# Local attention of a two-layer feed-forward block: the last window's probabilities turned in halves, the outputs turned in a row ahead of the output weights

## The chip, the cores and the metric

The kernel runs on all 8 cores of one Trainium2 chip, each core on its own stretch of tokens of one of two sequences; the cores exchange nothing. The metric is the device time of one execution in microseconds (us), that of the slowest core. A core has a matrix engine (TensorE, PE in the rows; its weight loads are PEld), a vector engine (VectorE, DVE), a scalar engine (ScalarE, ACT), GpSimd (POOL) and SyncE (SP, which issues the transfers). Matrix results land in PSUM, which has 8 banks of 512 float32 columns on 128 partitions.

## The reference, cut to what matters

The program computes `x + ffn(cond(x))`. `cond` is a hyperbolic attention block that the change does not touch. `ffn` is two layers of this form, on a sequence of 512 tokens of width 128 (8 heads of 64, windows of 64 tokens):

```python
def local_attention(q, k, v):
    # blocks of 64 queries; each sees its own block of keys and the one before
    bk, bv = (look_around(bk), look_around(bv))
    sim = jnp.einsum('bhwid,bhwjd->bhwij', bq, bk)
    sim = jnp.where(mask, -jnp.finfo(sim.dtype).max, sim)
    attn = jax.nn.softmax(sim, axis=-1)
    return jnp.einsum('bhwij,bhwjd->bhwid', attn, bv)

def _layer(x, wqkv, qs, ksc, wo, lg, lb, w1, b1, w2, b2):
    q, k, v = jnp.split(shift_token(x) @ wqkv, 3, axis=-1)
    q, k = rotary_xpos(l2norm(q) * qs, l2norm(k) * ksc)
    o = local_attention(q, k, v)
    x = x + o @ wo
    h = shift_token(x)                    # second half of the features comes from the token before
    h = (h - mean) / jnp.sqrt(var + 1e-05) * lg + lb
    a, g = jnp.split(h @ w1 + b1, 2, axis=-1)
    return x + (a * gelu(g)) @ w2 + b2
```

## The kernel before, in words

Each core holds two tiles of 128 tokens (tile 0 and tile 1, `TQ = 2`), so with the halo it computes three windows of 64 queries (`NW = 3`, numbered 0 to 2). Window 0 belongs to tile 0, windows 1 and 2 to tile 1. In layer 1 only the last 32 queries of window 0 are still needed; their path has its own functions (`few_...`). `PAIRS = 4` pairs of heads are handled as four 128x128 squares of probabilities per window.

Every engine has an instruction stream written out by hand and waits on counting semaphores (`q[...]`). An engine runs its stream in the order in which it is written, so the lists of calls at the ends of the blocks are the schedule. The change is in one stage of each layer, from the turned probabilities to the normalised features:

- ScalarE takes the exponentials of a window's scores, four of 128x128 each (L932, `window_exp`).
- TensorE turns the four squares into one PSUM bank (L691, `window_transpose`; `W_PT` names the bank of each window).
- The turned squares are copied from PSUM to the tile `pT_loc`: windows 0 and 1 by VectorE (L1381, 128x512 each; in layer 1 the few rows of window 0 at L1370, 32x256), window 2 by ScalarE (L944, 128x512).
- TensorE multiplies them with the values (L703, `window_values`; 8 products that show as 16 instructions; the last column sums the probabilities).
- VectorE normalises: a reciprocal (L1386) and a product into `o_loc` (L1387).
- TensorE turns the two squares of the output (L711, `window_out`; L682 in layer 1's `few_out`), and ScalarE copies them to `oT_loc` (L953, L948).
- TensorE multiplies with `wo` (L719, `tile_out`: tile 0 needs window 0, tile 1 needs windows 1 and 2).
- VectorE adds the residual (L1394, `add_attention`), TensorE shifts the second half of the features by a token (L727 and L729, `shifted`), VectorE takes the moments (L1399 to L1413; the wait for `shifted` is ahead of L1404), GpSimd raises the variance to the power -0.5 (L377), VectorE centres and scales (L1417).

VectorE does all of that for tile 0, from `add_attention(l, 0)` to `centre_and_scale(l, 0)`, before it begins `add_attention(l, 1)`. TensorE's order for whole windows in this stage is: transposes of windows 0 and 1, values 0, transposes 2, values 1, out 0, values 2, out 1, `tile_out(0)`, out 2, `shifted(0)`, `tile_out(1)`, then two dummy products (`stay_awake`, L386, which only keep the engine busy), `shifted(1)`, four more of them, and the feed-forward. No transfer is issued in this stage; SyncE's queue and GpSimd's stream are as they were.

Of the kernel before, what the change touches and what calls it, by code (L numbers as in the profile page):

```python
# [11 lines left out]
ACT = mybir.ActivationFunctionType  # L12
AXX = mybir.AxisListType.X

P = 128
CORES_PER_BATCH = 4
WARM = 14
WIN = 64
# [42 lines left out]
def adaln_ffn_kernel(nc, x, ada_pack, eye_pack, pre_pack, post_pack, local_pack, layer_pack, out):  # L61
# [6 lines left out]
    LD, LH = LOCAL_DIM, LOCAL_HEADS  # L68
# [3 lines left out]
    NW = WINDOWS  # L72
# [13 lines left out]
    with ExitStack() as ctx:  # L86
# [3 lines left out]
        bank = ctx.enter_context(nc.psum_tensor("bank", [P, 8, 512], F32))  # L90

        def bk(i, n=512, at=0):
            return bank[:, i, at:at + n]
# [15 lines left out]
        eye_f = parts["eye"]  # L109
# [94 lines left out]
        v_loc = sb("v_loc", [P, NW, LH, LD + 1])  # L204
# [6 lines left out]
        p_loc = sb("p_loc", [P, NW, PAIRS, P])  # L211
        pT_loc = sb("pT_loc", [P, NW, PAIRS, P])
# [7 lines left out]
        qT_mm kT_mm qT_act qT_dve kT_act kT_dve scores_mm probs_s pv_mm oraw_s oturn_mm otok_s oT_mm oT_s wo_mm asq_s gated_s tanh_in tanh_s a_s  # L220
        h2_s h2T_mm h2T_act h2T_dve fold_mm fold_s b1rep_s fixed_mm fixed_s ff_mm x_s rope_s
        lT_mm lT_act lT_dve lk_mm lq_mm lv_mm lksq_s lqsq_s lkterms_s lqterms_s lkrot_s lqrot_s lkn_mm lqn_mm lklog_s lqlog_s lkguess_s lqguess_s lkinv_s lqinv2_s lkb_mm lkeys_s lpick_mm lqinv_s lv_s lvmid_s
        ls_mm lmax_s lp_s lpT_mm lpT_act lpT_dve lpv_mm lo_s loT_mm loT_s lwo_mm lx1_s lsh_mm lhn_s lhT_mm lhT_act lhT_dve lg_mm la_mm lgate_s lff_s lf2_mm""".split()
        q = {n: ctx.enter_context(nc.semaphore(n)) for n in names}


# [9 lines left out]
        L_K, L_Q = (0, 1), (2, 3)  # L236
        L_V, L_KB = 0, (4, 5, 6, 7)
        L_KN, L_QN, L_QI = (4, 256), (1, 0), (1, 256)
        W_S, W_PT, W_PV, W_OT = ((2, 3), (4, 5), (6, 7)), (0, 1, 2), (3, 4, 6), (0, 1, 2)
        W_WO = (W_OT[0], W_OT[2])  # L240
        F_GATE, F_HID, F_UP, F_OUT, F_HT = (3, 0), (4, 1), (6, 2), (6, 2), (5, 7)

# [137 lines left out]
        def _(pe):  # L380
# [305 lines left out]
            def window_transpose(l, j):  # L686
                if j == 0:
                    pe.wait_ge(q["lv_s"], (l + 1) * TQ)
                for r in range(PAIRS):
                    pe.wait_ge(q["lp_s"], exps_up_to(l, j, r))  # L690
                    last = tr(bank[:, W_PT[j], r * P:(r + 1) * P], p_loc[:, j, r, :], eye_f)  # L691
                last.then_inc(q["lpT_mm"], 1)

            def window_values(l, j):
                if j == 1:
                    pe.wait_ge(q["lvmid_s"], (l + 1) * TQ)
                if j < 2:
                    pe.wait_ge(q["lpT_dve"], l * 2 + j + 1)
                else:
                    pe.wait_ge(q["lpT_act"], l + 1)  # L700
                for r in range(PAIRS):
                    for a in range(2):
                        last = mm(bank[WIN * a:WIN * a + WIN, W_PV[j], r * (LD + 1):(r + 1) * (LD + 1)],  # L703
                                  pT_loc[:, j, r, WIN * a:WIN * a + WIN], v_loc[:, j, 2 * r + a, :],
                                  start=True, stop=True, skip_group_check=True)
                last.then_inc(q["lpv_mm"], 1)

            def window_out(l, j):
                pe.wait_ge(q["lo_s"], l * NW + j + 1)
                for r in range(2):  # L710
                    last = tr(bank[:, W_OT[j], r * P:(r + 1) * P],  # L711
                              o_loc[:, j, 2 * r:2 * r + 2, :].rearrange("p r d -> p (r d)"), eye_f)
                last.then_inc(q["loT_mm"], 1)

            def tile_out(l, t):

                pe.wait_ge(q["loT_s"], l * NW + 2 * t + 1)
                for c in range(4):
                    last = mm(bk(W_WO[t], P, 3 * P), oT_loc[:, t, c // 2, c % 2, :], wo[l][:, c, :],  # L719
                              start=(c == 0), stop=(c == 3), skip_group_check=True)  # L720
                last.then_inc(q["lwo_mm"], 1)
# [32 lines left out]
            for l in range(DEPTH):  # L754
                tokens_T(l, 0)
                tokens_T(l, 1)
                for g in range(FOURS):
                    keys(l, g)
                for g in range(FOURS):
                    queries(l, g)  # L760
                key_norms(l)
                values(l, 0)
                query_norms(l)
                key_scales(l)
                if whole(l, 0):
                    window_mask(l, 0)
                    values(l, 1)
                    window_scores(l, 0)
                    query_scales(l)
                    window_mask(l, 1)  # L770
                    window_scores(l, 1)
                else:
                    few_mask(l)
                    values(l, 1)
                    few_scores(l)
                    window_mask(l, 1)
                    window_scores(l, 1)
                    query_scales(l)
                window_mask(l, 2)
                window_scores(l, 2)  # L780
                if whole(l, 0):
                    window_transpose(l, 0)
                    window_transpose(l, 1)
                    window_values(l, 0)
                    window_transpose(l, 2)
                    window_values(l, 1)
                    window_out(l, 0)
                else:
                    few_transpose(l)
                    window_transpose(l, 1)  # L790
                    few_values(l)
                    window_transpose(l, 2)
                    window_values(l, 1)
                    few_out(l)
                window_values(l, 2)
                window_out(l, 1)
                tile_out(l, 0)
                window_out(l, 2)
                shifted(l, 0)
                tile_out(l, 1)  # L800
                stay_awake(F_GATE[0], 2)
                shifted(l, 1)
                stay_awake(F_GATE[0], 4)
                norm_T(l, 0)
                up(l, 0, F_GATE, HID, "lg_mm")
                norm_T(l, 1)
                up(l, 0, F_HID, 0, "la_mm")
                up(l, 1, F_GATE, HID, "lg_mm")
                up(l, 1, F_HID, 0, "la_mm")
                down(l, 0)  # L810
                down(l, 1)

        @block.scalar
        def _(act):
# [124 lines left out]
                    ac(few_probs[:, g, :], bk(W_S[0][0], FEW, g * FEW), ACT.Exp, bias=less_logit[:, 0, g:g + 1],  # L939
                       scale=q_inv[:, g:g + 1]).then_inc(q["lp_s"], 1)  # L940

            def window_probs_T(l, j):
                act.wait_ge(q["lpT_mm"], l * NW + j + 1)
                ac(pT_loc[:, j, :, :].rearrange("p r c -> p (r c)"), bk(W_PT[j]), ACT.Copy).then_inc(q["lpT_act"], 1)  # L944

            def few_out_T(l):
                act.wait_ge(q["loT_mm"], l * NW + 1)
# [21 lines left out]
            for l in range(DEPTH):  # L969
                act.wait_ge(q["lT_mm"], l * TQ + 1)  # L970
                ac(hs_T[:, KEYS[l].start:P], bk(L_HS[0], P)[:, KEYS[l].start:P], ACT.Copy).then_inc(q["lT_act"], 1)
                nc.scalar.preload_act_table_set("natural_log_exp_and_others")
                for g in (1, 0):
                    key_squares(l, g)
                for g in range(FOURS):
                    query_squares(l, g)
                guess(l, 0)
                values(l, 0)
                guess(l, 1)
                values(l, 1)  # L980
                if whole(l, 0):
                    window_exp(l, 0)
                else:
                    few_exp(l)
                window_exp(l, 1)
                window_exp(l, 2)
                window_probs_T(l, 2)
                if whole(l, 0):
                    window_out_T(l, 0)
                else:  # L990
                    few_out_T(l)
                window_out_T(l, 1)
                window_out_T(l, 2)
                nc.scalar.preload_act_table(ACT.Gelu)
                norm_T(l, 0)
                gate(l, 0)
                gate(l, 1)

        @block.vector
        def _(dve):  # L1000
# [365 lines left out]
                v.tensor_tensor(less_logit[:, 0, 0:2], less_max[:, 0, 0:2], q_inv[:, 0:2], ALU.mult).then_inc(q["lmax_s"], 1)  # L1366

            def few_probs_turned(l):
                dve.wait_ge(q["lpT_mm"], l * NW + 1)
                v.tensor_copy(few_probs_T[P - FEW:P, :, :].rearrange("p g c -> p (g c)"), bk(W_PT[0], 2 * P)[P - FEW:P]).then_inc(q["lpT_dve"], 1)  # L1370

            def few_normalise(l):
# [4 lines left out]
                                ALU.mult).then_inc(q["lo_s"], 1)  # L1377

            def window_probs_T(l, j):
                dve.wait_ge(q["lpT_mm"], l * NW + j + 1)  # L1380
                v.tensor_copy(pT_loc[:, j, :, :].rearrange("p r c -> p (r c)"), bk(W_PT[j])).then_inc(q["lpT_dve"], 1)  # L1381

            def window_normalise(l, j):
                dve.wait_ge(q["lpv_mm"], l * NW + j + 1)
# [60 lines left out]
            for l in range(DEPTH):  # L1445
# [19 lines left out]
                if whole(l, 0):  # L1465
                    window_probs_T(l, 0)
                    window_probs_T(l, 1)
                    window_normalise(l, 0)
                else:
                    few_probs_turned(l)  # L1470
                    window_probs_T(l, 1)
                    few_normalise(l)
                window_normalise(l, 1)
                window_normalise(l, 2)
# [138 lines left out]
```

## Time and profile before

| what | us |
|---|---|
| median of 3 runs (136.59 to 146.48) | 136.65 |
| the profiled execution | 136.81 |
| its span, first to last instruction, slowest core (core 2) | 135.0 |
| busy in that span: TensorE | 121.2 (90%) |
| busy: VectorE | 78.2 (58%) |
| busy: ScalarE | 63.3 (47%) |
| busy: GpSimd | 37.8 (28%) |

The rows of this case come from the profiled execution. Its time is 1.8 us more than its span, which is start and end around the instructions. A good part of TensorE's busy time is the dummy products (39.3 us in 158 instructions). The ends of matrix instructions are modelled, so distances between starts say more than durations.

### The profile page before, as it was taken

Reading aid. Unit: us, or ns where it says so; the run is one execution under the profiler, and the core shown is the slowest. Engines: PE = TensorE matmul, PEld = TensorE weight load, DVE = VectorE, ACT = ScalarE, POOL = GpSimd, SP = SyncE. Lnnn points to the kernel's source line nnn. Section 1 sums busy time; section 2 is a strip of 40 time slices with the busy share of each in tenths; the row PEclk is TensorE's granted clock in tenths of the full one; section 3 lists DMA queues with packets and bytes.
Section 4 is the critical chain, followed back from the end, with each engine's and each line's share of the span. In section 5 each row is a group of like instructions: output and inputs, shape, how many; then the busy total and the mean of one; then the engine's idle time right before and its main releaser. Section 6 shows DMA issues by size and latency. Waiting matters only on the chain.

```text
span 135.0 us, 2937 instructions; the slowest of 8 cores (131.6 to 135.0 us)
## 1 busy us (share of the span) xinstructions
PE 121.2 (90%) x1141; PEld 71.7 (53%) x1141; DVE 78.2 (58%) x317; ACT 63.3 (47%) x132; POOL 37.8 (28%) x62
## 2 busy tenths in 40 slices
PE   6975999989999978999989698999889899999793
PEld 2331867444233444344634385668568765688382
DVE  1566446797012245786366579776555487755572
ACT  3011329478999871410024464295523572665140
POOL 8453042379900001122122038400110086000200
PEclk9999559999999999999999999999999999999999
DMA  2799999300000000000000000000000000000001
GB/s 58 167 282 276 321 335 343 141 5 0 0 0 5 2 0 5 0 0 0 2 0 0 0 5 0 7 0 5 0 0 0 0 5 0 7 0 0 5 0 39
DMA packets 1886, 6.80 MB, mean 50 GB/s; under 512 B 208, under 2 KB 1104, under 8 KB 1488
## 3 DMA queue, kind: packets, MB, share of 16 engines
q1 hardware_dynamic: 1872, 6.62, 15.9%
q8 instruction: 9, 0.15, 0.5%
q14 instruction: 5, 0.04, 0.1%
HBM read 6.48 MB, written 0.13 MB: 49 GB/s over the span
## 4 chain that ended last, share of the span: by engine, by line
PE 57%; DVE 26%; POOL 4%; issue 4%; ACT 4%; DMA 3%; SPq 1%; DVEq 0%; ACTq 0%; POOLq 0%
PE bank L386 10%; PE bank L475 7%; PE bank L741 4%; PE bank L462 4%; PE bank L409 4%; POOL sml L311 4%; DMA x_in<-in_x 3%; PE bank L554 3%; DVE room L1331 3%; PE bank L749 2%; PE bank L703 2%; PE bank L639 2%; PE bank L691 2%; DVE room L1324 2%; DVE less_max L1358 1%
## 5 line engine op out<-in xcount | busy, mean ns | idle before, releaser
L386 PE MATMUL bank<-warm 128*128 128x512 f16 x158 | 39.3, 400 | 1.7 <-DVE tiny_col L1094 1.0
L386 PEld LDWEIGHTS bank<-warm 128*128 128x128 f16 x158 | 15.7, 103 | 20.8 <-issue 3.9
L311 POOL TENSOR_TENSOR sml<-sml,half_powers 128x4 f32<-128x4 f32 (+1 forms) x9 | 7.9, 875 | 39.7 <-DVE sml L1230 18.8
L881 ACT ACTIVATE room<-bank 128x1024 f32<-128x1024 f32 (+1 forms) x20 | 15.8, 865 | 1.3 <-PE bank L462 1.1
L475 PE MATMUL bank<-room,v_aug 128*32 128x256 f32 (+1 forms) x160 | 10.9, 348 | 0.0
L377 POOL TENSOR_TENSOR sml<-sml,half_powers 128x1 f32<-128x1 f32 x4 | 2.2, 554 | 24.5 <-DVE sml L1413 24.5
L366 POOL TENSOR_TENSOR room<-room 128x512 f32<-128x512 f32 (+1 forms) x4 | 4.6, 1140 | 15.9 <-DVE room L1324 15.9
L932 ACT ACTIVATE p_loc<-bank,less_logit,q_inv 128x128 f32<-128x128 f32 x20 | 7.2, 469 | 1.9 <-DVE less_logit L1360 1.7
L1204 DVE COPY o_raw<-bank 128x256 f32<-128x256 f32 (+1 forms) x5 | 1.9, 372 | 8.7 <-PE bank L475 8.6
L462 PE MATMUL bank<-q_pad,k_T 64*128 64x512 f16 (+1 forms) x40 | 6.8, 343 | 0.0
L1324 DVE TENSOR_TENSOR room<-bank,rope_k 128x1024 f32<-128x1024 f32 (+1 forms) x4 | 4.4, 1092 | 3.0 <-PE bank L554 2.4
L462 PEld LDWEIGHTS bank<-q_pad,k_T 64*128 64x128 f16 x40 | 1.9, 92 | 6.9 <-ACT room L881 3.7
L639 PE MATMUL bank<-k_loc,q_loc 32*64 32x128 f32 x160 | 5.5, 274 | 0.0
L409 PE MATMUL bank<-pack_pre,hT 128*128 128x384 f32 (+1 forms) x8 | 5.0, 774 | 0.6 <-DVE hT L1114 0.6
L639 PEld LDWEIGHTS bank<-k_loc,q_loc 32*64 32x64 f32 x160 | 4.3, 131 | 1.6 <-issue 0.8
L820 ACT ACTIVATE sml<-sml,ones_col 128x4 f32<-128x4 f32 (+1 forms) x2 | 0.6, 297 | 9.7 <-DVE sml L1076 9.7
L475 PEld LDWEIGHTS bank<-room,v_aug 128*32 128x32 f32 x160 | 3.2, 108 | 3.3 <-issue 2.0
L691 PE MATMUL bank<-pack_eye,p_loc 128*128 128x128 f32 x20 | 4.3, 303 | 0.2
L922 ACT ACTIVATE v_loc<-bank 128x512 f32<-128x512 f32 x4 | 2.4, 599 | 4.2 <-PE bank L571 4.2
L369 POOL TENSOR_TENSOR q_loc<-room 128x384 f32<-128x384 f32 (+1 forms) x4 | 3.7, 934 | 1.1 <-DVE room L1331 1.1
L1358 DVE TENSOR_REDUCE less_max<-bank 128x4 f32<-128x512 f32 x5 | 3.4, 688 | 0.7 <-PE bank L639 0.6
L348 POOL TENSOR_SCALAR rope_k<-pack_local 128x256 f32<-128x256 f32 x8 | 3.8, 489 | 0.0
(261 smaller groups left out, 244.6 us busy)
## 6 DMA issues: line engine op xcount, KB each, us to landing
pack_layer<-in_layer SPq DMA_DIRECT2D x1, 1625.0 KB, 17.1
pack<-in_layer SPq DMA_DIRECT2D x1, 1625.0 KB, 21.0
pack_local<-in_local SPq DMA_DIRECT2D x1, 1028.0 KB, 13.7
pack_post<-in_post SPq DMA_DIRECT2D x1, 706.0 KB, 9.3
pack_pre<-in_pre SPq DMA_DIRECT2D x1, 640.0 KB, 7.4
pack_ada<-in_ada SPq DMA_DIRECT2D x1, 387.5 KB, 5.4
x_in<-in_x SPq DMA_DIRECT2D x4, 64.0 KB, 3.3
out<-x_layer SPq DMA_DIRECT2D x2, 64.0 KB, 1.5
```

The costliest lines, as they stand in the source:

```text
L311: pool_v.tensor_tensor(y, a, exponent.to_broadcast([P, *like]), ALU.pow).then_inc(q["root_s"], 1)
L386: mm(bk(spare), warm[:, :], warm[:, :].unsqueeze(1).to_broadcast([P, 4, P]), start=True, stop=True)
L409: mm(bk(QKV[t], n), hT[:, t * P:(t + 1) * P], w_kvq[:, 0:n], start=True, stop=True).then_inc(q["qkv_mm"], 1)
L462: last = mm(bk(2 * (n % 2) + hp, 2 * width), k_T[two, g, kt * P:(kt + 1) * P], q_pad[two, g, 2 * hp:2 * hp + 2, first:first + width], star ...
L475: last = mm(bank[32 * j:32 * j + 32, 4 + u % 2, 0:width], v_aug[:, kt, 4 * g + j, :], probs[:, n % 3, j // 2, (j % 2) * width:(j % 2 + 1) ...
L639: last = mm(bank[WIN * a:WIN * a + WIN, W_S[j][h // 2], g * P:(g + 1) * P], q_loc[dims, g, i, j * WIN:(j + 1) * WIN], k_loc[dims, g, i, j ...
L691: last = tr(bank[:, W_PT[j], r * P:(r + 1) * P], p_loc[:, j, r, :], eye_f)
L741: last = mm(bank[0:cn, to[t], c * P + cols.start:c * P + cols.stop], w1[l][:, at + c0:at + c0 + cn], hT[:, t * P + cols.start:t * P + cols ...
L881: ac(probs[:, n % 3, :, 0:width], bank[:, 2 * (n % 2):2 * (n % 2) + 2, 0:width], ACT.Exp, scale=2.0 ** (-2 * EXP_SCALE_BITS) / math.sqrt(H ...
L932: ac(to[:, r], S, ACT.Exp, bias=less_logit[:, j, r:r + 1], scale=q_inv[:, j * PAIRS + r:j * PAIRS + r + 1]).then_inc(q["lp_s"], 1)
L1324: v.tensor_tensor(k_terms[:, g, :, :, KEYS[l]], x, rope_l[l][1][:, :, :, KEYS[l]], ALU.mult).then_inc(q["lkterms_s"], 1)
L1358: link(v.tensor_reduce(less_max[:, j, :].rearrange("p (g b) -> p b g", b=2), scores_of(j), AXX, ALU.max, negate=True))
```

## The change

The bank of window 2's turned probabilities becomes two banks, 2 and 5, each with two of the four squares. TensorE counts each half (`llast_mm`). VectorE copies the first half and ScalarE the second, 128x256 each, where ScalarE copied all 128x512 before. The values of window 2 follow in two halves that wait for the one and the other copy. TensorE's order becomes: transposes 2, values 1, values 2, then the outputs of the three windows turned in a row, then `tile_out(0)` and `tile_out(1)`, and only then `shifted(0)`. On VectorE the new half copy stands ahead of the normalisation of window 0. Semaphore counts of `lpT_mm` change with it.

```diff
-        W_S, W_PT, W_PV, W_OT = ((2, 3), (4, 5), (6, 7)), (0, 1, 2), (3, 4, 6), (0, 1, 2)
+        W_S, W_PT, W_PV, W_OT = ((2, 3), (4, 5), (6, 7)), (0, 1, (2, 5)), (3, 4, 6), (0, 1, 2)
...
+            def last_transpose(l, half):
+                for r in (2 * half, 2 * half + 1):
+                    pe.wait_ge(q["lp_s"], exps_up_to(l, 2, r))
+                    last = tr(bk(W_PT[2][half], P, r % 2 * P), p_loc[:, 2, r, :], eye_f)
+                last.then_inc(q["llast_mm"], 1)
+
+            def last_values(l, half):
+                pe.wait_ge(q[("llast_dve", "llast_act")[half]], l + 1)
+                for r in (2 * half, 2 * half + 1):
+                    for a in range(2):
+                        last = mm(bank[WIN * a:WIN * a + WIN, W_PV[2], r * (LD + 1):(r + 1) * (LD + 1)],
+                                  pT_loc[:, 2, r, WIN * a:WIN * a + WIN], v_loc[:, 2, 2 * r + a, :],
+                                  start=True, stop=True, skip_group_check=True)
+                if half:
+                    last.then_inc(q["lpv_mm"], 1)
...
                     window_values(l, 0)
-                    window_transpose(l, 2)
-                    window_values(l, 1)
-                    window_out(l, 0)
                 else:
                     few_transpose(l)
                     window_transpose(l, 1)
                     few_values(l)
-                    window_transpose(l, 2)
-                    window_values(l, 1)
+                last_transpose(l, 0)
+                last_transpose(l, 1)
+                window_values(l, 1)
+                last_values(l, 0)
+                last_values(l, 1)
+                if whole(l, 0):
+                    window_out(l, 0)
+                else:
                     few_out(l)
-                window_values(l, 2)
                 window_out(l, 1)
+                window_out(l, 2)
                 tile_out(l, 0)
-                window_out(l, 2)
+                tile_out(l, 1)
                 shifted(l, 0)
-                tile_out(l, 1)
                 stay_awake(F_GATE[0], 2)
                 shifted(l, 1)
...
-            def window_probs_T(l, j):
-                act.wait_ge(q["lpT_mm"], l * NW + j + 1)
-                ac(pT_loc[:, j, :, :].rearrange("p r c -> p (r c)"), bk(W_PT[j]), ACT.Copy).then_inc(q["lpT_act"], 1)
+            def last_probs_T(l):
+                act.wait_ge(q["llast_mm"], 2 * l + 2)
+                ac(pT_loc[:, 2, 2:4, :].rearrange("p r c -> p (r c)"), bk(W_PT[2][1], 2 * P), ACT.Copy).then_inc(q["llast_act"], 1)
...
+            def last_probs_T(l):
+                dve.wait_ge(q["llast_mm"], 2 * l + 1)
+                v.tensor_copy(pT_loc[:, 2, 0:2, :].rearrange("p r c -> p (r c)"), bk(W_PT[2][0], 2 * P)).then_inc(q["llast_dve"], 1)
...
                     window_probs_T(l, 1)
+                    last_probs_T(l)
                     window_normalise(l, 0)
                 else:
                     few_probs_turned(l)
                     window_probs_T(l, 1)
+                    last_probs_T(l)
                     few_normalise(l)
```

## Rows read from the trace of the kernel before

**Rows 1.** Span and granted TensorE clock of single cores

```profile
core 0: 131.6 us, clock 1.000
...
core 2: 135.0 us, clock 0.975
```

**Rows 2.** Chain that ended last, layer 0: start us, us, what

```profile
95.05 0.30 DVE x_between L1394
...
96.60 0.57 POOL sml L377
...
97.55 0.21 DVE x_between L1394
```

**Rows 3.** TensorE's timeline, layer 0: start, us, engine, line, tiles

```profile
91.42 0.73 PE L691 MATMUL bank<-pack_eye,p_loc 128*128 128x128 f32 x4
92.08 0.69 PE L703 MATMUL bank<-v_loc,pT_loc 128*64 128x65 f32 x16
92.69 0.44 PE L711 MATMUL bank<-pack_eye,o_loc 128*128 128x128 f32 x2
93.06 0.69 PE L703 MATMUL bank<-v_loc,pT_loc 128*64 128x65 f32 x16
93.68 0.44 PE L711 MATMUL bank<-pack_eye,o_loc 128*128 128x128 f32 x2
93.95 1.06 PE L719 MATMUL bank<-pack_layer,oT_loc 128*128 128x128 f32 x8
94.84 0.38 PE L711 MATMUL bank<-pack_eye,o_loc 128*128 128x128 f32 x2
95.39 0.43 PE L727 MATMUL bank<-x_between,pack_local 128*128 128x64 f32 x2 [0.16 <-DVE x_between L1394]
95.70 1.16 PE L719 MATMUL bank<-pack_layer,oT_loc 128*128 128x128 f32 x8
96.69 0.59 PE L386 MATMUL bank<-warm 128*128 128x512 f16 x2
97.79 0.43 PE L727 MATMUL bank<-x_between,pack_local 128*128 128x64 f32 x2 [0.51 <-DVE x_between L1394]
98.07 0.39 PE L729 MATMUL bank<-x_between,pack_local 128*128 128x64 f32 x2
```

**Rows 4.** VectorE's timeline, layer 0

```profile
90.06 1.42 DVE L1381 COPY pT_loc<-bank 128x512 f32<-128x512 f32 x2
...
92.81 0.18 DVE L1386 RECIPROCAL o_den<-bank 128x4 f32<-128x4 f32 x1 [0.63 <-PE bank L703]
93.03 0.42 DVE L1387 TENSOR_TENSOR o_loc<-bank,o_den 128x256 f32<-128x256 f32 x1
```

**Rows 5.** ScalarE's timeline, layer 0

```profile
92.18 0.60 ACT L944 ACTIVATE pT_loc<-bank 128x512 f32<-128x512 f32 x1 [0.42 <-PE bank L691]
93.17 0.39 ACT L953 ACTIVATE oT_loc<-bank 128x256 f32<-128x256 f32 x1 [0.39 <-PE bank L711]
```

**Rows 6.** Layer 1, VectorE's timeline: the half-width copy on 32 partitions

```profile
117.58 0.43 DVE L1370 COPY few_probs_T<-bank 32x256 f32<-32x256 f32 x1
```

**Rows 7.** Layer 1, the same points of TensorE's timeline

```profile
120.54 0.66 PE L682 MATMUL bank<-pack_eye,o_loc 64*128 64x64 f32 x4
121.13 0.69 PE L703 MATMUL bank<-v_loc,pT_loc 128*64 128x65 f32 x16
...
123.46 0.43 PE L727 MATMUL bank<-x_between,pack_local 128*128 128x64 f32 x2 [0.16 <-DVE x_between L1394]
123.77 1.16 PE L719 MATMUL bank<-pack,oT_loc 128*128 128x128 f32 x8
```

**Rows 8.** Busy time in stretches: PE, PEld, DVE, ACT, POOL; granted clock; DMA

```profile
6.80:13.60 6.80, 4.10 (x18) 1.96 (x17) 4.29 (x21) 1.02 (x4) 2.82 (x5) 0.99 0.95 278
13.60:20.40 6.80, 6.80 (x18) 5.11 (x19) 3.09 (x9) 1.97 (x6) 1.67 (x2) 0.51 1.01 339
...
92.00:98.80 6.80, 6.13 (x66) 4.76 (x66) 3.77 (x18) 3.04 (x5) 0.56 (x1) 1.00 0.01 2
```

More of the change, by code:

```diff
@@ L222, in adaln_ffn_kernel @@
         lT_mm lT_act lT_dve lk_mm lq_mm lv_mm lksq_s lqsq_s lkterms_s lqterms_s lkrot_s lqrot_s lkn_mm lqn_mm lklog_s lqlog_s lkguess_s lqguess_s lkinv_s lqinv2_s lkb_mm lkeys_s lpick_mm lqinv_s lv_s lvmid_s
-        ls_mm lmax_s lp_s lpT_mm lpT_act lpT_dve lpv_mm lo_s loT_mm loT_s lwo_mm lx1_s lsh_mm lhn_s lhT_mm lhT_act lhT_dve lg_mm la_mm lgate_s lff_s lf2_mm""".split()
+        ls_mm lmax_s lp_s lpT_mm lpT_dve llast_mm llast_act llast_dve lpv_mm lo_s loT_mm loT_s lwo_mm lx1_s lsh_mm lhn_s lhT_mm lhT_act lhT_dve lg_mm la_mm lgate_s lff_s lf2_mm""".split()
         q = {n: ctx.enter_context(nc.semaphore(n)) for n in names}
@@ L696, in window_values @@
                     pe.wait_ge(q["lvmid_s"], (l + 1) * TQ)
[L697 to L700, printed above, removed]
+                pe.wait_ge(q["lpT_dve"], l * 2 + j + 1)
                 for r in range(PAIRS):
@@ L986, in _ @@
                 window_exp(l, 2)
-                window_probs_T(l, 2)
+                last_probs_T(l)
                 if whole(l, 0):
@@ L1368, in few_probs_turned @@
             def few_probs_turned(l):
-                dve.wait_ge(q["lpT_mm"], l * NW + 1)
+                dve.wait_ge(q["lpT_mm"], l * 2 + 1)
                 v.tensor_copy(few_probs_T[P - FEW:P, :, :].rearrange("p g c -> p (g c)"), bk(W_PT[0], 2 * P)[P - FEW:P]).then_inc(q["lpT_dve"], 1)
@@ L1379, in window_probs_T @@
             def window_probs_T(l, j):
-                dve.wait_ge(q["lpT_mm"], l * NW + j + 1)
+                dve.wait_ge(q["lpT_mm"], l * 2 + j + 1)
                 v.tensor_copy(pT_loc[:, j, :, :].rearrange("p r c -> p (r c)"), bk(W_PT[j])).then_inc(q["lpT_dve"], 1)
+            def last_probs_T(l):
+                dve.wait_ge(q["llast_mm"], 2 * l + 1)
+                v.tensor_copy(pT_loc[:, 2, 0:2, :].rearrange("p r c -> p (r c)"), bk(W_PT[2][0], 2 * P)).then_inc(q["llast_dve"], 1)
             def window_normalise(l, j):
@@ L1471, in _ @@
                     window_probs_T(l, 1)
+                    last_probs_T(l)
                     few_normalise(l)
```

## Prediction, on record before the changed kernel was run

> **What bounds the kernel now.** I read the spans of the cores first, then the chain that ended last, then the timelines of TensorE, VectorE and ScalarE in the stage that the change touches, and last the busy time by stretches. Core 2 is the slowest with 135.0 us; core 0, whose clock never fell, needs 131.6 [rows 1]. What happens before the first layer is not touched, so this difference stays out of the sum.
>
> In the stage itself TensorE's queue sets the pace. From the transposes of window 2 at 91.42 to the first product with `wo` at 93.95 the starts follow each other without a wait on another engine: transposes 2, values 1, out 0, values 2, out 1, `tile_out(0)`, out 2 [rows 3]. Then the pace goes over to a relay on tile 0: VectorE adds the residual at 95.05, TensorE shifts at 95.39, GpSimd takes the power at 96.60, VectorE centres, and only behind that, at 97.55, comes the residual of tile 1 [rows 2]. So what matters is when `shifted(0)` starts. `tile_out(1)` at 95.70 runs in the shadow of that relay: VectorE isn't ready for its result for more than a microsecond [rows 2, 3]. Layer 1 has the same shape, with `shifted(0)` at 123.46 and `tile_out(1)` at 123.77 [rows 7].
>
> **The half copies.** Removed is ScalarE's copy of 128x512, 0.60 us. It ran from 92.18 to 92.78 while TensorE was at values 1 and out 0, and values 2 began at 93.06 [rows 3, 5]: it held up nothing, so its removal by itself is worth 0. Added are two copies of 128x256. ScalarE's is priced by its other copy of that size, 0.39 [rows 5]. VectorE's is not in the trace with 128 partitions: from below half of a whole copy's 0.71 (1.42 for two), 0.35; from above the whole 0.71 [rows 4]. I take the 0.43 of the copy with the same 256 columns on 32 partitions [rows 6], the nearest form.
>
> Two of the four transposes are through at about 91.42 + 0.44 = 91.86, by the duration of the other pairs [rows 3]; VectorE is free of its whole copies at 90.06 + 1.42 = 91.48 [rows 4]. So its half copy runs from 91.90 to 92.33 and ScalarE's from 92.18 to 92.57. The values that wait for them come up on TensorE at 92.69 (first half) and 93.00 (second half): values 1 starts at 92.08 as before and takes 0.61 from start to next start, half of a window's 0.62 is 0.31 [rows 3]. Neither new wait should hold TensorE. Its queue was not stopped at these points before, so there is nothing to gain there either; what changes is only that values 2 starts 0.37 earlier, because out 0 no longer stands ahead of it.
>
> **VectorE's order.** The half copy now stands ahead of three normalisations, each 0.64 (a reciprocal at 92.81, the product from 93.03 to 93.45) [rows 4]. Back to back without any overlap they end at 92.33 + 3 x 0.64 = 94.25. If the last one waits only for values 2, it ends at 92.69 + 0.69 + 0.04 + 0.64 = 94.06. I take 94.09, as successive VectorE instructions overlap a little, and another 0.04 until TensorE sees it: 94.13. (If the half copy costs the whole 0.71, this is up to 0.28 later.)
>
> **TensorE's order, layer 0.** After: values 2 from 92.69 to 93.31; out 0, out 1 and out 2 at 0.27 each (93.68 to 93.95) [rows 3], so at 93.31, 93.58 and from 93.85 on; out 2 waits for the normalisation until 94.13. `tile_out(0)` follows at 94.40, where it was at 93.95. It needs ScalarE's copy of out 0, which ends at about 93.31 + 0.44 + 0.04 + 0.39 = 94.18: in time. `tile_out(1)` comes 0.89 later (93.95 to 94.84) at 95.29; ScalarE's copy of out 2 ends at 94.13 + 0.44 + 0.04 + 0.39 = 95.00, in time as well. `shifted(0)` stands behind all of it, another 0.89 later, at 96.18, where it was at 95.39. VectorE's residual would have been there already at 94.40 + 1.10 + 0.30 = 95.80 (1.10 from 93.95 to 95.05) [rows 2, 3]. So 0.79 later; the pair of shifts then starts without a wait and takes 0.39 instead of 0.43 to 0.45 (97.79 against 98.07) [rows 3], 0.05 back. Layer 0 loses 0.74, call it 0.7. In parts: 0.89 for `tile_out(1)` that leaves the shadow, 0.27 for out 2, some 0.28 for the wait on the third normalisation, less 0.65: the way from `tile_out(0)` to `shifted(0)` was 1.44 (93.95 to 95.39), of which 0.55 lay behind the 0.89 of the products, and out 0 takes 0.27 instead of 0.37.
>
> **Layer 1.** The same with the few rows: out 0 started at 120.54 and the next group at 121.13, 0.59 [rows 7]. Now values 2 is at 120.54, `few_out` at 121.16, out 1 at 121.75, out 2 at 122.02, `tile_out(0)` at 122.29, `tile_out(1)` at 123.18, `shifted(0)` at 124.07, with the wait for the normalisation perhaps 0.03 more. It was at 123.46: 0.61 to 0.64 later, less 0.05, so 0.6. VectorE is behind by about one half copy here as well, but `few_out`'s longer time covers it.
>
> **What follows.** Nothing downstream takes this back. The residual of tile 1 stands behind the centring of tile 0 on VectorE, and `shifted(1)` and everything of the feed-forward stand behind that; they move by the same amount. That `tile_out(1)` is done 0.4 earlier is worth 0, since VectorE does not come to it sooner. The dummy products fill a wait that only grows. ScalarE's earlier end brings nothing as it then waits for the normalised features.
>
> **Sum.** 136.81 for the profiled execution (135.0 of span and 1.8 around it) + 0.7 + 0.6 = 138.1. The profiled execution was 0.16 above the median of the runs, so 138.0 as a median: 1.0% slower, inside the 2% that a measurement of this kernel can tell from no change.
>
> **The clock.** TensorE waits more: before `shifted(1)` it sat idle for 0.51 [rows 3], which becomes about 0.5 + 0.7 + 0.3 = 1.5, as the dummy products now start behind `shifted(0)` directly, and there is the 0.28 ahead of out 2. In this execution the granted clock fell once, to 0.51 (the lower of its levels, 1.2 of 2.4 GHz) from 13.6 to 20.4 us, after a stretch in which TensorE was busy for 4.10 of 6.80 us; in the stage here it is busy for 6.13 of 6.80 and the clock is full [rows 8]. No row shows how it answers to 1.3 us more of waiting. I take no fall, since the clock stayed full through the waits that this stage has already. The Trainium skill (TensorE: Matmul & The Clock Gate, "HAM oscillation — how this bites in real kernels") says that waits between bursts of matmuls can set the array back to half rate, so that the next burst starts slow; the trace agrees in that one place, and by this rule the stage would come out as in the second rival.
>
> **Rivals.**
> 1. *Tile 1 sets the end, and the time falls.* If what follows were governed by tile 1's product with `wo`, an earlier `tile_out(1)` would be a gain: 95.70 to 95.29 and 123.77 to 123.18, together 1.0, so 136.65 - 1.0 = 135.7. It decides from the point where VectorE is free for tile 1's residual before `tile_out(1)` has ended. For it: `tile_out(1)` is the last product. Against it: VectorE takes up that residual at 97.55 right behind tile 0's centring, about 0.7 us after `tile_out(1)` is through (95.70 + 1.16) [rows 2, 3]. Chance 0.05.
> 2. *The clock falls in the stage.* Price: one fall is what core 2 has over core 0, 135.0 - 131.6 = 3.4 [rows 1], so 138.0 + 3.4 = 141.4. For it is the added waiting and the fall that the trace shows once; against it that the clock stayed full in this stage through every wait of the kernel before [rows 8]. Chance 0.06.
> 3. *The new waits cost.* The half copy at 0.71 delays the third normalisation by 0.28 in each layer, and each of the two new waits on TensorE opens a gap as long as the 0.16 ahead of `shifted(0)` [rows 3]: 0.56 + 0.64 = 1.2 more, 139.2. The copies' chance to be that dear is small as a copy of 256 columns took 0.43. Chance 0.12.
> 4. *The wait for the third normalisation vanishes* (copy at 0.35, more overlap on VectorE). Then out 2 goes at 93.85, but `tile_out(0)` still waits until 94.22 for ScalarE: 0.2 less in layer 0 and next to nothing in layer 1, 137.8. Chance 0.10.
>
> **How the numbers follow.** The forecast itself, 138.0, has 0.67, with 137.6 to 138.5 around it. The range from 136.9 to 139.2 takes in the third and fourth rival and some unexplained gain; rivals 1 and 2 and some of the tails stay outside, under 2 in 10. Faster by over 2% (under 133.9) has no case that reaches it: 0.02. Slower by over 2% (over 139.4) is the second rival and the tail of the third: 0.09. Within 2%: 0.89.
>
> **What would show it.** Right: in layer 0 `shifted(0)` starts near 96.2 on the old clock of the trace, directly behind `tile_out(1)` and without a wait for VectorE; values 2 starts directly behind values 1; out 2 waits 0.2 to 0.3 for VectorE; the idle time ahead of `shifted(1)` is near 1.5; the stretch from transposes 2 to GpSimd's power is longer by 0.7 in layer 0 and by 0.6 in layer 1, all stretches else are as long as before. Wrong: values 2 waits for a copy, `tile_out` waits for ScalarE, the residual of tile 1 starts before the centring of tile 0 would have allowed, or the clock of the stage is under 1.00.

## The result, and the profile after

The changed kernel takes 140.6 to 141.0 us where the kernel before takes 136.7: a ratio of 1.030, 95% interval 1.026 to 1.034. It is slower by 3%, against the 1.0% of the forecast (138.0) and outside its range (136.9 to 139.2). It lies next to the second rival, 141.4, which had 0.06.

One remark for all times below: in part of the executions of most kernels here, the one before included, some cores are granted 0.81 of the full clock from about 79 us on, or less (three of six executions of the changed kernel took 153.3 us that way), so distances within a stage are read on cores without that, and an experiment that had too few executions without it gives no time.

The spans of the changed kernel, to hold against [rows 1]:

```profile
core 0: 136.3 us, clock 0.975
...
core 2: 138.9 us, clock 0.951
...
core 7: 138.5 us, clock 0.951
```

Core 0's clock never fell in the kernel before and it took 131.6; now it has a fall to half rate and takes 4.7 more. Core 2 had one fall, ahead of the layers, and now has two, 3.9 more. (The stage itself starts 0.4 later on core 0 and 0.4 earlier on core 2, which is the difference between the two.) TensorE's timeline of the changed kernel on core 2 in layer 0, to hold against [rows 3]; the line numbers have moved: L708 is the transposes of window 2, L700 values 1, L715 values 2, L724 the outputs, L732 `tile_out`, L740 `shifted`:

```profile
91.00 0.74 PE L708 MATMUL bank<-pack_eye,p_loc 128*128 128x128 f32 x4
91.67 0.69 PE L700 MATMUL bank<-v_loc,pT_loc 128*64 128x65 f32 x16
92.19 0.64 PE L715 MATMUL bank<-v_loc,pT_loc 128*64 128x65 f32 x16
92.75 1.33 PE L724 MATMUL bank<-pack_eye,o_loc 128*128 128x128 f32 x6
93.92 1.95 PE L732 MATMUL bank<-pack_layer,oT_loc 128*128 128x128 f32 x16
95.71 0.33 PE L740 MATMUL bank<-x_between,pack_local 128*128 128x64 f32 x2
95.88 0.59 PE L386 MATMUL bank<-warm 128*128 128x512 f16 x2
98.01 0.43 PE L740 MATMUL bank<-x_between,pack_local 128*128 128x64 f32 x2 [1.54 <-DVE x_between L1413]
```

Transposes 2 start 0.42 earlier on this clock than before (91.00 against 91.42), so the forecast's points are shifted by that: `shifted(0)` was forecast for 95.76 and came at 95.71, `tile_out(0)` for 93.98 and came at 93.92, the wait ahead of `shifted(1)` for about 1.5 and was 1.54. From transposes 2 to `shifted(0)` it is 4.71 instead of 3.97, and to `shifted(1)` 7.01 instead of 6.37. VectorE's half copy and its last product, against [rows 4, 6], and out 2, which waits for it, from the chain that ended last:

```profile
91.48 0.42 DVE L1400 COPY pT_loc<-bank 128x256 f32<-128x256 f32 x1 [0.41 <-PE bank L708]
...
93.17 0.42 DVE L1406 TENSOR_TENSOR o_loc<-bank,o_den 128x256 f32<-128x256 f32 x1
```

```profile
93.65 0.44 PE bank L724 x2
```

The half copy took 0.42 (forecast 0.43), and out 2 started at 93.65 (forecast 93.71 on this clock). The schedule of layer 0 came out nearly as worked out, then. What did not is the clock. Busy time by stretches, changed kernel, first core 0 (layer 0), then core 2 (layer 1); the columns are those of [rows 8]:

```profile
91.20:98.00 6.80, 4.76 (x34) 3.57 (x33) 3.27 (x17) 2.23 (x4) 1.12 (x2) 0.98 0.00 0
98.00:104.80 6.80, 6.80 (x34) 6.18 (x34) 2.43 (x9) 1.59 (x6) 0.00 (x0) 0.52 0.00 0
```

```profile
125.30:128.70 3.40, 1.63 (x9) 0.93 (x9) 1.71 (x11) 0.26 (x1) 1.03 (x2) 1.00 0.02 5
...
129.50:136.00 6.50, 6.50 (x32) 5.68 (x33) 2.80 (x11) 1.51 (x6) 0.00 (x0) 0.51 0.00 0
```

On core 0 the clock is at its lower level (0.52, 1.2 of 2.4 GHz) over the feed-forward of layer 0, on core 2 over that of layer 1, in each case just after the stretch with the long wait. All eight cores of this execution have such a fall, each in one of the two layers only, though the wait is 1.53 to 1.54 in both; none had one in the kernel before. A fall is likely here, not certain: in the execution of 140.97 us two cores have a mean clock of 1.000 and took 133.4 us. The price shows in the chain, in the products of the feed-forward; first core 2, where layer 0 ran at the full clock, then core 0, where it did not:

```profile
101.06 2.10 PE bank L754 x18
103.16 1.68 PE bank L762 x12
```

```profile
99.06 3.70 PE bank L754 x18
102.76 2.51 PE bank L762 x12
```

From `shifted(1)` of layer 0 to the first product of layer 1 it is 6.75 us without a fall and 9.7 with one; from `shifted(1)` of layer 1 to the end of the span 9.14 and 12.13. A fall costs 3.0 us. The slowest cores, 2, 6 and 7, are those with a whole fall ahead of the layers and one in a layer.

### The profile page after: what moved, and what is told of

Read it like the earlier page. It is cut to its first block, busy times and chain, and to the rows that moved or that the text cites. A ratio compares the mean times of both kernels' runs of the same rounds, so it can differ in the third digit from the quotient of the medians.

```text
span 138.9 us, 2939 instructions; the slowest of 8 cores (136.3 to 138.9 us)
## 1 busy us (share of the span) xinstructions
PE 123.4 (89%) x1141; PEld 73.8 (53%) x1141; DVE 78.7 (57%) x319; ACT 62.9 (45%) x132; POOL 37.7 (27%) x62
## 4 chain that ended last, share of the span: by engine, by line
PE 57%; DVE 26%; POOL 4%; issue 4%; ACT 4%; DMA 2%; SPq 1%; DVEq 0%; ACTq 0%; POOLq 0%
PE bank L386 10%; PE bank L475 7%; PE bank L754 6%; PE bank L462 4%; PE bank L409 3%; POOL sml L311 3%; PE bank L762 3%; PE bank L732 3%; PE bank L554 3%; PE bank L639 2%; DMA x_in<-in_x 2%; DVE room L1346 2%; DVE o_loc L1406 2%; DVE less_max L1373 1%; PE bank L571 1%
## 5 line engine op out<-in xcount | busy, mean ns | idle before, releaser
L754 PE MATMUL bank<-hT,pack 128*128 128x32 f32 (+3 forms) x24 | 5.2, 397 | 0.5 <-ACT hT L973 0.5
L754 PEld LDWEIGHTS bank<-hT,pack 128*128 128x128 f32 (+1 forms) x24 | 4.9, 306 | 0.8 <-ACT hT L973 0.8
L740 PE MATMUL bank<-x_between,pack_local 128*128 128x64 f32 x8 | 1.5, 274 | 3.1 <-DVE x_between L1413 3.1
```

The source lines that it names most:

```text
L754: last = mm(bank[0:cn, to[t], c * P + cols.start:c * P + cols.stop], w1[l][:, at + c0:at + c0 + cn], hT[:, t * P + cols.start:t * P + cols ...
```

## The experiments

The theory to test: the new order costs 1.3 us, as worked out, and the rest is one fall of the clock in a layer, brought by TensorE's longer wait ahead of `shifted(1)`. The main rival: the order costs all of it and the clock is a bystander. This table comes from the traces of all runs: the distance from the first transpose of window 2 to the first product of `shifted(1)` in each layer (median of the cores of the profiled execution that have none of the 0.81; they lie within 0.03 of each other), the sum of the two layers against the kernel before, and how many cores of the profiled executions had a fall to half rate in a layer.

| kernel | layer 0 | layer 1 | sum | cores that fell |
|---|---|---|---|---|
| before | 6.38 | 6.51 | | 0 of 8 |
| changed | 7.01 | 7.21 | +1.33 | 8 of 8 |
| changed, 8 dummies (two runs) | 7.00 | 7.21 | +1.32 | 0 of 16 |
| changed, 5 dummies | 7.00 | 7.21 | +1.32 | 1 of 8 |
| before, all 6 dummies out | 6.37 | 6.51 | 0 | 8 of 8 |
| before, 2 dummies out | 6.38 | 6.51 | 0 | 1 of 8 |
| halves alone | 6.60 | 6.94 | +0.65 | 0 of 8 |
| order alone | 7.20 | 7.17 | +1.48 | 7 of 8 |
| changed, `tile_out(1)` back | 6.75 | 6.96 | +0.82 | 0 of 8 |
| `tile_out(0)` ahead of out 1 (two runs) | 6.21 | 6.34 | -0.34 | 0 of 16 |

**Filling the wait.**

```diff
-                stay_awake(F_GATE[0], 2)
+                stay_awake(F_GATE[0], 8)
                 shifted(l, 1)
```

> The changed kernel with six more dummy products between shifted(0) and shifted(1), 6 x 0.216 = 1.3 us that lie inside the 1.54 us wait ahead of shifted(1). Theory (the order costs 1.3 us, the rest of the 4.1 us is one fall of TensorE's clock in a layer, brought by that wait): no fall behind 90 us on any core, 138.0 us (137.7 to 138.4). Rival (the new order itself costs all 4.1 us, the clock is a bystander): unchanged at 140.8 us.

> The changed kernel with eight instead of two dummy products between shifted(0) and shifted(1), timed again beside the others of this set. Theory (order 1.3 us, the rest of the loss is a fall of the clock in a layer): no fall to half rate behind 90 us on any core, 138.0 us (137.7 to 138.4), 1.010 of the kernel before. Rival (the order costs all of it): 140.8 us.

In the profiled execution of both runs no core fell in a layer, and the wait ahead of `shifted(1)` shrank to 0.24 us while `shifted(1)` itself came no earlier and no later. Core 2 of the second run, TensorE in layer 0, with the 18 products of the feed-forward at the full clock:

```profile
95.70 0.43 PE L740 MATMUL bank<-x_between,pack_local 128*128 128x64 f32 x2 [0.24 <-DVE x_between L1413]
...
98.59 2.26 PE L754 MATMUL bank<-hT,pack_layer 128*128 128x64 f32 x18
```

Cores that kept the full clock throughout took 133.6 us (core 0 of the first run, this core 2 of the second), against 131.6 to 132.3 of the three such cores of the kernel before: 1.3 to 2.0 more. The 138.0 us are not borne out as a time: the lowest of both runs is 140.2 us, an execution without a trace whose slowest core has a mean clock of 0.960, so whether a fall in a layer is part of it is open; the ratio of the second run is 1.013 with an interval of 0.996 to 1.030. The kernel with five dummy products gave a time:

```diff
-                stay_awake(F_GATE[0], 2)
+                stay_awake(F_GATE[0], 5)
```

> The changed kernel with five instead of two dummy products ahead of shifted(1): about half of the 1.54 us wait is filled (3 x 0.216 = 0.65, 0.9 us remain). If the fall hangs on the single long wait, 0.9 us are near the 0.5 us of the kernel before and at most one or two of eight cores fall to half rate behind 90 us, 138.0 us; if it hangs on all that TensorE waits in the stage, about half of the cores still fall and the time is that of a core that falls, 140.8 us.

Three of its five executions took 137.3 to 137.95 us against 136.29 of the kernel before in the same run, a ratio of 1.008 (1.005 to 1.011): the 1.0% of the forecast. Its core 0, TensorE, layer 0, and its spans:

```profile
93.12 0.33 PE L740 MATMUL bank<-x_between,pack_local 128*128 128x64 f32 x2
93.29 1.24 PE L386 MATMUL bank<-warm 128*128 128x512 f16 x5
95.43 0.43 PE L740 MATMUL bank<-x_between,pack_local 128*128 128x64 f32 x2 [0.89 <-DVE x_between L1413]
```

```profile
core 0: 133.3 us, clock 1.000
...
core 2: 135.9 us, clock 0.975
core 3: 136.2 us, clock 0.974
```

With 0.89 us of wait left instead of 1.54, seven of eight cores kept the clock through both layers. Core 2 did not, in layer 1, and its last stretch (`shifted(1)` to the end) is 12.28 instead of 9.15. The other two executions took 140.9 and 141.1 us, with two cores and one at a mean clock of 0.951, which is what core 2 of the changed kernel has with its two falls: filling half of the wait makes the fall rare, not impossible. The rival, that the order costs everything, is out: the order is unchanged in these kernels, and of the 3.0% that the change costs 2.2 are back in those three executions.

**The wait without the order.**

```diff
                 tile_out(l, 1)
-                stay_awake(F_GATE[0], 2)
                 shifted(l, 1)
-                stay_awake(F_GATE[0], 4)
                 norm_T(l, 0)
```

> The kernel before, nothing moved, but the two dummy products ahead of shifted(1) and the four behind it left out: TensorE waits about 0.6 us more ahead of shifted(1) (0.51 becomes 1.1) and 0.86 us more ahead of the transposes of the normalised features. Theory (waiting alone brings the clock down): the clock falls in a layer on most cores and the time rises by the 3.0 us that one fall costs from shifted(1) to the next layer, 139.7 us. Rival (the order is the cost): 136.7 us, as none of these products is waited for.

Every core fell, and the distances up to `shifted(1)` are those of the kernel before to 0.01. Core 1, TensorE's timeline and a stretch:

```profile
95.62 0.43 PE L727 MATMUL bank<-x_between,pack_local 128*128 128x64 f32 x2 [0.94 <-DVE x_between L1392]
...
98.05 0.47 PE L734 MATMUL bank<-pack_eye,xn 128*128 128x128 f32 x1 [0.35 <-DVE xn L1415]
98.31 3.91 PE L741 MATMUL bank<-hT,pack_layer 128*128 128x64 f32 x18
```

```profile
97.00:104.00 7.00, 6.65 (x33) 5.89 (x33) 2.88 (x11) 1.59 (x6) 0.56 (x1) 0.54 0.00 0
```

The 18 products take 3.91 instead of the 2.26 above. Waiting alone brings the fall; it does not take the new order. The run gives no time to hold against the 139.7: its executions took 141.9 to 144.6 us, those of the kernel before in the same run 136.8 to 142.0. With only the two ahead of `shifted(1)` left out:

```diff
                 tile_out(l, 1)
-                stay_awake(F_GATE[0], 2)
                 shifted(l, 1)
```

> The kernel before with only the two dummy products ahead of shifted(1) left out: the wait there becomes 1.1 us, the four products behind it stay. Starts of shifted(0) and shifted(1) as in the kernel before (6.27 and 8.67 us after the first transpose of window 0 in layer 0). Theory that waiting alone brings the clock down: some cores fall to half rate in a layer, fewer than without all six, 136.7 to 139.7 us. Rival (it takes the new order): none falls, 136.7 us.

The wait (core 3), and a stretch of the one core that fell (core 1):

```profile
95.08 0.43 PE L727 MATMUL bank<-x_between,pack_local 128*128 128x64 f32 x2 [0.94 <-DVE x_between L1393]
```

```profile
94.00:102.00 8.00, 6.57 (x39) 5.54 (x38) 3.56 (x16) 2.26 (x8) 1.04 (x2) 0.79 0.00 0
```

The ratio is 1.011 (0.998 to 1.024), which is not clear of no change. That it takes the new order is refuted by the kernel without all six; here the longer wait reached one core of eight, as the remaining 0.89 did in the kernel with five dummies. The two kernels of this section also show that the longest wait alone does not decide: it is 0.94 in both, yet eight cores fell in the one and one in the other. Without the four products behind `shifted(1)` the feed-forward begins 1.27 after `shifted(1)` instead of 2.13, and a wait of 0.35 opens ahead of the second turn of the normalised features (L734, in the rows above); the 0.86 of waiting ahead of these turns that was expected did not come. How the waits of a stage add up no run shows. The run without all six shows one thing more, that those four products are not free: core 6 of the kernel without all six kept the clock in layer 0 and needed 6.46 us from `shifted(1)` to the next layer instead of 6.75.

**The two parts of the change.** First the halves alone, with TensorE's order put back:

```diff
                 last_transpose(l, 0)
                 last_transpose(l, 1)
                 window_values(l, 1)
+                if whole(l, 0):
+                    window_out(l, 0)
+                else:
+                    few_out(l)
                 last_values(l, 0)
                 last_values(l, 1)
-                if whole(l, 0):
-                    window_out(l, 0)
-                else:
-                    few_out(l)
                 window_out(l, 1)
-                window_out(l, 2)
                 tile_out(l, 0)
-                tile_out(l, 1)
+                window_out(l, 2)
                 shifted(l, 0)
+                tile_out(l, 1)
```

> The changed kernel with TensorE's order of outputs, values 2 and weights put back as before; what remains of the change is window 2's turned probabilities in two banks, copied in halves by VectorE and ScalarE. Theory: nothing waited for ScalarE's whole copy, so 136.7 us (136.4 to 137.0), shifted(0) starts where it did and the clock stays full in the layers. Rival (the half copy ahead of VectorE's normalisations is part of the cost): out 1 waits 0.1 to 0.3 us longer in each layer, 137.0 to 137.4 us.

The rival was nearer: 0.22 in layer 0 and 0.43 in layer 1, more than its 0.1 to 0.3, 0.65 together, with no fall. No time came of it (140.4 to 142.4 us, in the profiled execution with two cores at 0.81). TensorE and VectorE on core 4:

```profile
91.87 0.69 PE L700 MATMUL bank<-v_loc,pT_loc 128*64 128x65 f32 x16
92.70 0.44 PE L724 MATMUL bank<-pack_eye,o_loc 128*128 128x128 f32 x2
```

```profile
91.68 0.42 DVE L1400 COPY pT_loc<-bank 128x256 f32<-128x256 f32 x1 [0.41 <-PE bank L708]
...
92.23 0.42 DVE L1406 TENSOR_TENSOR o_loc<-bank,o_den 128x256 f32<-128x256 f32 x1
```

VectorE waits 0.41 for the first two transposes and copies before it normalises window 0, so out 0 starts 0.83 after values 1 instead of 0.61 [rows 3]; in layer 1 `few_out` waits 0.36 for VectorE. In the order of the kernel before, the half copies are a loss.

Then the order alone, on the kernel before:

```diff
                     window_values(l, 0)
-                    window_transpose(l, 2)
-                    window_values(l, 1)
-                    window_out(l, 0)
                 else:
                     few_transpose(l)
                     window_transpose(l, 1)
                     few_values(l)
-                    window_transpose(l, 2)
-                    window_values(l, 1)
+                window_transpose(l, 2)
+                window_values(l, 1)
+                window_values(l, 2)
+                if whole(l, 0):
+                    window_out(l, 0)
+                else:
                     few_out(l)
-                window_values(l, 2)
                 window_out(l, 1)
+                window_out(l, 2)
                 tile_out(l, 0)
-                window_out(l, 2)
+                tile_out(l, 1)
                 shifted(l, 0)
-                tile_out(l, 1)
```

> The kernel before with only TensorE's order changed to that of the changed kernel; window 2's probabilities stay in one bank and ScalarE copies them whole. Theory: shifted(0) is 0.7 to 0.8 us later in layer 0 and 0.6 to 0.7 in layer 1, values 2 waits 0.1 us for ScalarE, the wait ahead of shifted(1) is 1.5 us and the clock falls in a layer: 140.7 us (140.2 to 141.2). Rival (halves and order cost together): 138.0 us or less.

Its two executions without the 0.81 took 140.54 and 140.65 us, as expected. Core 6:

```profile
93.36 0.44 PE L711 MATMUL bank<-pack_eye,o_loc 128*128 128x128 f32 x2 [0.16 <-DVE o_loc L1387]
93.63 1.95 PE L719 MATMUL bank<-pack_layer,oT_loc 128*128 128x128 f32 x16
...
97.72 0.43 PE L727 MATMUL bank<-x_between,pack_local 128*128 128x64 f32 x2 [1.54 <-DVE x_between L1394]
```

The wait and the falls come with the order; in the new order the halves take 0.2 off layer 0, because values 2 and with it the third normalisation come earlier, and nothing off layer 1 (7.17 against 7.21). Last, one call of the change moved back:

```diff
                 tile_out(l, 0)
-                tile_out(l, 1)
                 shifted(l, 0)
+                tile_out(l, 1)
```

> The changed kernel with one call moved back: tile_out(1) stands behind shifted(0) again, all else as changed. Theory: shifted(0) waits for VectorE's residual instead of for tile_out(1), so it is 0.4 us later than in the kernel before instead of 0.74 in layer 0 (0.3 instead of 0.6 in layer 1), the wait ahead of shifted(1) is back near 0.5 us, the clock does not fall in the layers: 137.3 us (136.9 to 137.7). Rival (out 2 in the row and the half copies bring the fall): 140 us or more, with a fall to half rate in a layer.

```profile
93.21 0.43 PE L740 MATMUL bank<-x_between,pack_local 128*128 128x64 f32 x2 [0.38 <-DVE x_between L1413]
93.48 1.11 PE L732 MATMUL bank<-pack_layer,oT_loc 128*128 128x128 f32 x8
...
95.61 0.43 PE L740 MATMUL bank<-x_between,pack_local 128*128 128x64 f32 x2 [0.59 <-DVE x_between L1413]
```

On its core 0 `shifted(0)` waits for VectorE again, the wait ahead of `shifted(1)` is 0.59, no core fell in a layer, and the change costs 0.82 up to `shifted(1)` instead of 1.33: 0.37 in layer 0 and 0.45 in layer 1, where 0.4 and 0.3 were expected. That one call makes the long wait. As a time the 137.3 is neither borne out nor refuted.

**The other way round.**

```diff
                 window_values(l, 2)
-                window_out(l, 1)
                 tile_out(l, 0)
+                window_out(l, 1)
                 window_out(l, 2)
```

> The kernel before with one call moved: tile_out(0) goes ahead of out 1, the opposite of the change. Theory (the start of shifted(0) sets the layer): tile_out(0) and shifted(0) start 0.27 us earlier in each layer and nothing else is on the path: 136.1 us (135.9 to 136.4). Rival (tile 1's product sets the end): out 1 and out 2 come 0.6 us later and so does the end of tile_out(1), 136.7 to 137.5 us.

> The kernel before with tile_out(0) ahead of out 1, again. In the first run of it shifted(1) came 0.17 and 0.18 us earlier in the two layers by the trace, so 136.65 - 0.35 = 136.3 us where no core of the chip is slowed from 73 us on; where that happens, 0.3 to 0.4 us less than the kernel before under the same condition.

Core 0 of the second run:

```profile
90.71 1.16 PE L719 MATMUL bank<-pack_layer,oT_loc 128*128 128x128 f32 x8
91.70 0.60 PE L711 MATMUL bank<-pack_eye,o_loc 128*128 128x128 f32 x4
92.25 0.43 PE L727 MATMUL bank<-x_between,pack_local 128*128 128x64 f32 x2
92.83 1.16 PE L719 MATMUL bank<-pack_layer,oT_loc 128*128 128x128 f32 x8 [0.15 <-ACT oT_loc L953]
```

`shifted(0)` is 0.18 earlier in either layer, on every core of both runs without the 0.81; 0.27 was expected, and out 1 and out 2, now both ahead of it, take the difference. The time shows none of it: 136.2 against 136.3 us in the second run, ratio 1.003 (0.998 to 1.009); the first run gave no time. The early fall [rows 8], worth some 3 us to a core [rows 1], moves the slowest core by more: the kernel before itself spread from 134.5 to 136.7 us in that run. So the waits ahead of that fall were filled as well:

```diff
-WARM = 14
+WARM = 18
...
-            stay_awake(QKV[0], 6)
+            stay_awake(QKV[0], 10)
...
                 tr(bank[:, XT[t // 2], t % 2 * P:(t % 2 + 1) * P], xn[:, t, :], eye_f).then_inc(q["xT_mm"], 1)
+            stay_awake(QKV[0], 2)
```

> The same with tile_out(0) ahead of out 1, and with ten more dummy products in the waits of the first 14 us (four more at the start, four more ahead of the wait for the normalised input, two behind its transposes), where the clock fell on five of eight cores of the kernel before. Theory (waiting alone brings the clock down; one fall costs a core some 3 us): no fall to half rate between 5 and 20 us on any core, all cores as long as the three that never fell, less 0.5 us: 133.5 us (133.1 to 134.2). Rival (the fall comes from elsewhere, or the dummy products get in the way): 136.0 us or more.

> tile_out(0) ahead of out 1 and ten more dummy products in the first 14 us, again. In the first run no core fell to half rate early, but all eight were granted 0.81 from about 73 us to 133 us and took 137.2 to 137.7 us. If that came from the chip of that run, the cores stay at full clock here and take about 131.3 us each, 133.2 us in all, 0.975 of the kernel before. If it comes with eight cores reaching the dense stretch together, the 0.81 is seen again on most cores and the time is 139.4 us.

The first run missed its number, 133.5: no core fell to half rate, as the theory has it, but all eight were granted 0.81 from about 79 us on (the expectation above has 73 to 133; the traces have 79 to the end). Spans, and two stretches on core 0; 0.89 over the first is the full clock for 4.1 us and 0.81 for the rest:

```profile
core 0: 137.5 us, clock 0.919
core 1: 137.7 us, clock 0.920
```

```profile
75.00:85.00 10.00, 9.76 (x156) 6.63 (x158) 7.62 (x17) 4.40 (x11) 5.74 (x6) 0.89 0.02 4
120.00:130.00 10.00, 9.39 (x84) 7.15 (x80) 5.29 (x25) 3.64 (x8) 1.10 (x2) 0.81 0.01 2
```

It still took 139.4 us against 140.1 of the kernel before (0.988, 0.977 to 0.999). In the second run, on another chip, the 0.81 stayed away:

```profile
core 0: 132.3 us, clock 0.998
core 1: 131.7 us, clock 1.000
core 2: 133.1 us, clock 0.987
```

134.85 us, 0.987 of the kernel before (0.978 to 0.996), where 133.2 and 0.975 were expected: the cores took 131.3 to 133.1 us instead of about 131.3. That is 1.3% below the kernel before, by filling waits and moving one call against the direction of the change; as the moved call alone showed no gain in time, the gain is put down to the filled waits, though no run has these alone. Core 2 shows one fall elsewhere.

## Why the prediction was wrong, point by point

- *The half copies, worth 0 by themselves.* Their durations were right (0.42 against 0.43, ScalarE's ready in time). The 0 holds only in the new order, and there only nearly (1.33 with them, 1.48 without); alone they cost 0.65, because VectorE's half copy stands ahead of the normalisation that out 0 waits for. The forecast had that delay in its sum for the new order, not as a price of the halves.
- *The new order, 0.7 and 0.6.* The sum was right, 1.33 against 1.3 up to `shifted(1)`, but that it is so near is partly luck: 0.63 against 0.74 in layer 0 and 0.70 against 0.6 in layer 1. In layer 0 values 2 and out 0 came 0.08 and 0.14 earlier than forecast, the points from out 2 to `shifted(0)` within 0.06; the pair of shifts gave back 0.10, not 0.05. In layer 1 `shifted(0)` came 0.80 later, not 0.61 to 0.64: that `few_out`'s longer time covers VectorE's delay was wrong, as out 2 waits for VectorE there too, by 0.3 (core 2, chain):

```profile
121.94 0.44 DVE o_loc L1406
...
122.42 0.44 PE bank L724 x2
```

- *What follows takes nothing back.* Right: at the full clock 6.75 and 9.12 to 9.15 us from `shifted(1)` on, in both kernels. (The "more than a microsecond" for which VectorE is not ready for `tile_out(1)` is 0.7 by the prediction's own rows, 97.55 against 95.70 + 1.16.)
- *The dummy products fill a wait that only grows.* Right as a schedule (1.54 against about 1.5), and the place where the loss came from.
- *"I take no fall."* This is the step that failed. The reason given was that the clock had stayed full through the waits the stage already had. The longest of them was 0.51, and that said nothing about 1.54. So the fall stands in the sum at 0 where it cost 3.0: every core of the profiled execution fell once in a layer. The second rival had the mechanism; its price of 3.4, from two cores that differ in more than one fall, was 3.0. 138.1 + 3.0 = 141.1 for an execution like the profiled one of before, and 140.6 to 141.0 were measured. The Trainium skill (TensorE: Matmul & The Clock Gate, "HAM oscillation — how this bites in real kernels") tells of waits between bursts of matmuls that set the array back to half rate. The trace agrees on all eight cores of the profiled execution; the example in the Trainium skill has longer waits, for transfers, and here 1.54 us of waiting for VectorE were enough.
- *Rivals 1, 3 and 4* did not occur. An earlier `tile_out(1)` gained nothing, the two waits for half copies did not show on TensorE (values 2 starts 0.52 after values 1), and out 2 did wait for VectorE in both layers.

Shown by the runs: the order's 1.3 us, that the long wait comes from `tile_out(1)` ahead of `shifted(0)`, that filling it removes the falls, that waits without the order bring them, and the 3.0 of a fall. Not shown: how the single waits of the stage add up to a fall, why a core fell in one layer and not in the other, and how much of the 1.3 belongs to the wait for the third normalisation (0.3 of waiting in each layer, but no run takes it away).

## What to carry to other kernels

Work that stands in the shadow of another engine's chain does two things: it costs nothing there, and it keeps the matrix engine busy. Moving it ahead of that chain costs up to its length (here 0.25 us in each layer for a product of 0.89, since `shifted(0)` would have waited 0.38 for VectorE anyway), and then perhaps a second time, when the empty shadow lets the clock fall for the products that come next. Where a schedule is moved, count the matrix engine's new waits and refill them with dummy products in the same edit.

## What the runs showed of the hardware that was not expected

- A fall in a layer cost 2.9 to 3.0 us on each of the eight cores of the changed kernel, whichever layer it hit, more than twice what the order itself cost. A shorter one (core 1 of the kernel before with two dummy products left out) cost 1.45: 8.20 instead of 6.75 us from `shifted(1)` to the next layer.
- Once no core fell early, all eight could be granted 0.81 for 57 us and more (137.2 to 137.7 us each), in one run of two with the same kernel. In the run with halves alone two cores of one die had it (138.6 and 138.3 us) while the other two of that die did not (133.1 and 133.4). Neither of the two runs of this kernel tells what chose between them.
